# Stacks copied within SBUF, one product for B and C, score products in pairs, further banks for two tiles, a new order, no unread products

**Profile.** The page is one execution under the profiler, slowest core; times in us unless marked ns, Lnnn a source line. Parts: engine busy times, 40 slices in busy tenths (PEclk is TensorE's granted clock), DMA queues, the critical chain, the costliest instruction groups (busy, mean ns, idle before and its releaser), DMA issues.

```text
span 937.0 us, 20807 instructions
## 1 busy us (share of the span) xinstructions
PE 862.4 (92%) x8161; PEld 569.5 (61%) x8161; DVE 614.4 (66%) x2022; ACT 527.6 (56%) x942; POOL 219.0 (23%) x305
## 2 busy tenths in 40 slices
PE   5898999999998999999989999999998999998996
PEld 2446747677664556756766557656675576743565
DVE  5766586674868854687855776666787656654334
ACT  3453644555676598767385544856355546653552
POOL 2333243113122003331042204231045131100000
PEclk9999999999999999999999999999999999998799
DMA  9200113032032001032002400040202111220000
GB/s 318 91 1 13 35 42 73 3 91 70 1 93 81 11 1 35 3 80 67 3 3 69 103 11 3 2 111 4 68 14 60 23 35 35 69 69 14 1 1 23
DMA packets 23277, 42.88 MB, mean 46 GB/s; under 512 B 2814, under 2 KB 16652, under 8 KB 21388
## 3 DMA queue, kind: packets, MB, share of 16 engines
q1 hardware_dynamic: 23180, 41.55, 16.0%
HBM read 26.60 MB, written 14.68 MB: 44 GB/s over the span
## 4 chain that ended last, share of the span: by engine, by line
PE 57%; DVE 18%; ACT 12%; issue 10%; POOL 3%; DMA 0%; POOLq 0%; DVEq 0%; ACTq 0%
PE bank L874 8%; PE bank L887 8%; PE bank L666 6%; PE bank L685 5%; PE bank L473 4%; PE bank_heads L820 3%; PE bank L468 3%; PE bank L609 3%; PE bank L806 2%; DVE st L928 2%; DVE sm L921 2%; PE bank L697 2%; PE bank_mamba L473 2%; POOL sm L1596 1%; ACT PT L1533 1%
## 5 line engine op out<-in xcount | busy, mean ns | idle before, releaser
L1596 POOL TENSOR_TENSOR sm<-sm,neg_half 128x4 f32<-128x4 f32 x56 | 59.9, 1069 | 539.0 <-DVE sm L942 520.2
L1554 ACT ACTIVATE HF<-bank,w_columns 128x512 f32<-128x512 f32 x96 | 65.6, 686 | 80.3 <-PE bank L874 79.8
L874 PE MATMUL bank<-T,w_we 128*128 128x512 f32 x192 | 103.2, 624 | 5.3 <-ACT HF L1554 5.1
L887 PEld LDWEIGHTS bank<-w_we,HF 128*128 128x128 f32 x768 | 91.7, 192 | 16.1 <-issue 15.4
L887 PE MATMUL bank<-w_we,HF 128*128 128x128 f32 x768 | 94.1, 276 | 0.2 <-DVE R L1365 0.2
L1533 ACT ACTIVATE PT<-bank 128x512 f32<-128x512 f32 x128 | 74.1, 596 | 28.2 <-PE bank L806 25.5
L921 DVE TENSOR_REDUCE sm<-bank 128x4 f32<-128x512 f32 (+1 forms) x104 | 64.9, 644 | 34.5 <-PE bank_heads L781 15.5
L1365 DVE SCALAR_TENSOR_TENSOR R<-bank,sm,R 128x128 f32<-128x128 f32 x192 | 53.9, 342 | 42.7 <-PE bank L887 42.7
L1615 POOL TENSOR_SCALAR PT<-w_shapes,sm 128x128 f32<-128x128 f32 x128 | 53.4, 436 | 99.6 <-DVE sm L1060 73.3
L666 PE MATMUL bank<-A,w_w 128*128 128x128 f32 x512 | 72.3, 284 | 4.7 <-ACT HT L1489 2.4
L666 PEld LDWEIGHTS bank<-A,w_w 128*128 128x128 f32 x512 | 62.4, 191 | 19.2 <-ACT HT L1489 9.1
(11 more groups left out here) (224 smaller groups left out, 1788.1 us busy)
## 6 DMA issues: line engine op xcount, KB each, us to landing
KS<-k_parts SPq DMA_DIRECT2D x16, 384.0 KB, 6.3
QS<-q_parts SPq DMA_DIRECT2D x16, 384.0 KB, 5.3
w_w<-in_w_w SPq DMA_DIRECT2D x2, 2048.0 KB, 12.1
k_parts<-PT SPq DMA_DIRECT2D x16, 256.0 KB, 2.9
q_parts<-HT SPq DMA_DIRECT2D x8, 384.0 KB, 2.6
A<-in_x SPq DMA_DIRECT2D x8, 256.0 KB, 3.0
CT<-in_ctxT SPq DMA_DIRECT2D x8, 256.0 KB
A<-in_ctx SPq DMA_DIRECT2D x8, 256.0 KB, 3.4
```

Of the source, the lines that this page charges most:

```text
L874: mm(bank[g][0][:], wt["we1"][:, e, f * P:(f + 1) * P], flat(T[g]), start=True, stop=True).then_inc(counted["e_up"][g], 1)
L887: last = mm(bank[g][1][:, b * P:(b + 1) * P], HF[e % 2][g][:, f, b * P:(b + 1) * P], wt["we2"][:, e, f, :], start=(f == 0), stop=(f == FT1 ...
L1554: act.activation(HFW[g][:, 2 * (e % 2) + f, :], bank[g][0][:], ACT.Gelu, bias=col["b1"][:, n:n + 1]).then_inc(counted["e_act"][g], 1)
L1596: pool.tensor_tensor(sm[6][g][:, first:first + GB], sm[7][g][:, 0:GB], neg_half[:], ALU.pow)\
```

**Timings so far.**

| what | value |
|---|---|
| median of three runs | 938.64 us (933.24 to 938.66) |
| profiled execution | 938.78 us, its span 937.0 us |
| TensorE (PE) busy | 862.4 us, 92% |
| TensorE weight load (PEld) busy | 569.5 us, 61% |
| VectorE (DVE) busy | 614.4 us, 66% |
| ScalarE (ACT) busy | 527.6 us, 56% |
| GpSimd (POOL) busy | 219.0 us, 23% |
| granted TensorE clock, mean | 0.985 of full |

**Computes.**

```python
# stage 1: Mamba-2 (state 128, 4 heads of 64, conv of 4 taps)
proj = einsum('bld,pd->blp', rmsnorm(x), in_proj_w)   # z, x_ssm, Bm, Cm, dt_raw
h = h * dA_t + dtx_t * B_t;  y_t = einsum('bhpn,bhn->bhp', h, C_t)     # scan over time
# stage 3: expert choice, 8 experts, hidden 512
h = gelu(einsum('nekd,edf->nekf', xin, w1)); h = einsum('nekf,efd->nekd', h, w2)
# stage 5: cross-attention, 16 heads of 8
q, k, v = query @ Wq.T + bq, ctx @ Wk.T + bk, ctx @ Wv.T + bv
out = softmax(q k^T / sqrt(8)) v @ Wo.T + bo
# stage 6: 6 experts, top 2, hidden 256
h = gelu(x @ W1[e] + b1[e]); y = h @ W2[e] + b2[e]; out = sum_e combine[e] * y[e]
```

**Patch.**

- q and k parts are copied straight from their SBUF tiles into the stacks, one transfer per slot and half (12 for q and 12 for k of a tile, 64 rows of 1 KB each) instead of 4 + 3 transfers to device memory and 2 + 2 back; the heads' columns are reordered to suit.
- B^T C is formed from one product with the weight W_B^T W_C, made once on TensorE; one 512-wide product and one eviction per tile go.
- The weights' score products are issued for both halves of the rows alternately, into two banks, in steps of eight instead of four.
- Tile 7 uses a shared bank in turn with its own for the first and for the second product of stage 6, tile 0 one for the first product of stage 3.
- The turns of every engine are new; TensorE's hold no `h` and `m` any more. The last 70 or so of TensorE's turns are all tile 7's.

```diff
-                wide(g, 0, wt["inT"][:, 512:640], t, "m_b")
+                if number(i, g) == 0:
+                    mm(bank[g][0][:, 0:P], wt["bc"][:, 1, :], wt["bc"][:, 0, :], start=True, stop=True)\
+                        .then_inc(gram_weight, 1)
-            def m_c(i, g):
-                pe.wait_ge(*at(i, g, "m_b_sb"))
-                wide(g, 0, wt["inT"][:, 640:768], flat(T[g]), "m_c")
+            def m_bc(i, g):
+                pe.wait_ge(gram_weight_sb, 1)
+                wide(g, 0, w_gram[:], flat(T[g]), "m_bc")
...
-                    last = mm(bank[g][1][:, b * P:(b + 1) * P], A[0][g][:, b, :], A[1][g][:, b, :],
+                    last = mm(bank[g][1][:, b * P:(b + 1) * P], T[g][:, b, :], A[1][g][:, b, :],
...
+        def up_bank(i, g, n):
+            return 3 if number(i, g) == tiles - 1 and n % 2 else 0
+        def down_bank(i, g, e):
+            return 2 if number(i, g) == tiles - 1 and e % 2 == 0 else 1
+        def choice_bank(i, g, e):
+            return 2 if number(i, g) == 0 and e % 2 else 0
...
-            def stack_q(i, g):
-                stacks_read(i, g)
-                sp.wait_ge(q_out[g], i * 48 + 48)
-                qd = q_parts[g].rearrange("s (d j r) n -> (s d) j r n", d=HD, j=2)
-                for j in range(2):
-                    sp.dma_start(stacks(i, g)[0][64 * j:64 * j + KROWS], qd[:, j])\
-                        .then_inc(stack_in[number(i, g) % SETS], 16)
+            def to_stack(stack_, part, slots, i, g):
+                for slot in slots:
+                    for j in range(2):
+                        sp.dma_start(stack_[64 * j + HD * slot:64 * j + HD * slot + HD], part[64 * j:64 * j + 64])\
+                            .then_inc(stack_in[number(i, g) % SETS], 16)
+            def stack_q(part):
+                slots = {"h": (0, 1, 2), "m": (3, 4), "l": (5,)}[part]
...
             def x_weights(n):
-                b, s, j = n // 4, n % 4 // 2, n % 2
-                rows = slice(64 * j, 64 * j + SROWS)
+                b, s = n // 2, n % 2
...
-                    if n >= 2:
-                        pe.wait_ge(counted["x_p"][g], nth(i, g, "x_p", n - 2))
+                    else:
+                        pe.wait_ge(counted["x_p"][g], nth(i, g, "x_p", 2 * n - 1))
                     for m in range(4):
-                        last = mm(bank[g][n % 2][:, m * P:(m + 1) * P], k_set[rows, 4 * s + m, b * P:(b + 1) * P],
-                                  q_set[rows, 4 * s + m, b * P:(b + 1) * P], start=True, stop=True)
+                        for j in range(2):
+                            rows = slice(64 * j, 64 * j + SROWS)
+                            last = mm(bank[g][j][:, m * P:(m + 1) * P], k_set[rows, 4 * s + m, b * P:(b + 1) * P],
+                                      q_set[rows, 4 * s + m, b * P:(b + 1) * P], start=True, stop=True)
...
-            def filler(k, last_read):
-                def step(i, g):
-                    if k in shared:
-                        pe.wait_ge(*at(*shared[k], last_read))
-                    mm(bank[0][k][:], dense[:, 0:P], dense, start=True, stop=True)
...
-                x_max(3), x_max(4), x_max(5), x_max(6), x_max(7), x_nmt, x_weights(0), x_weights(1), x_values(0),
-                x_weights(2), x_values(1), x_weights(3), x_values(2), x_weights(4), x_values(3), x_weights(5),
+                x_max(3), x_max(4), x_max(5), x_max(6), x_max(7), x_nmt, x_weights(0), x_values(0), x_weights(1), x_values(1), x_values(2), x_weights(2), x_values(3),
```

More of the change, by code:

```diff
@@ L41 @@
 SROWS = KROWS + 2
+N_STACK = 16 * 2 * 2 * SLOTS
 SETS = 2
@@ L52 @@
     "shapes": "shapes columns",
-    "mamba": "inT dtT",
+    "mamba": "inT bc dtT",
     "rows": "rows",
@@ L85 @@
            "x_at_sb n4_row2 n4_row3 e_xt_sb e_gt_sb e_exp e_ct_sb n5_row2 n5_row3",
-    "mamba_pe": "m_xt m_xs0 m_b m_xs1 m_c m_dtt m_dt m_gram m_z0 m_xhr0 m_xhr1 m_z1 m_out0 m_out1",
+    "mamba_pe": "m_xt m_xs0 m_xs1 m_bc m_dtt m_dt m_gram m_z0 m_xhr0 m_xhr1 m_z1 m_out0 m_out1",
     "mamba_dve": "m_stats m_moments m_sq m_ms m_norm0 m_norm1"
@@ L110 @@
 COUNTED = {"m_rd": GB, "m_seg": GB, "m_yb": GB, "m_l": GB, "m_mix": GB, "f_up": NE0, "f_act": NE0, "f_down": 4,
-           "x_a": 2 * GB, "x_amax": 4 * GB, "x_b": 4 * GB, "x_p": 4 * GB, "x_pv": 4 * GB,
+           "x_a": 2 * GB, "x_amax": 4 * GB, "x_b": 2 * GB, "x_p": 4 * GB, "x_pv": 4 * GB,
            "e_up": NE1 * FT1, "e_act": NE1 * FT1, "e_down": NE1, "e_acc": NE1 - 1}
@@ L129 @@
-        "mm5576m765655677655675755765755576675566766566m66mmm66666666mmm66666666mmm66666667mmm767mmm7mmm7mmm7mmm7"
-        "mmm7mmmmm76mm677mm777777mmmmm7767777677776677777777mmm77777777766766mm66767mm76766mmm7767766777677766777"
-        "677767767"
+        "00001000122000000000000111011000111010101111000110122202201000200000201001001022012110022102101002100000"
+        "11112212010201010101010210212101000100012000200020001000100020000100221110001021100001000120002000220012"
+        "01121002102122121231233323213323211131113311131113311311311233111311131231123232121123123211321121131331"
@@ new lines @@
+        "13121112111321321233132323233324344432434443223224322444322244222442224422242224223223422343432324223343"
+        "22432232242442242322223422432344323424343444354555435455545334335335433343533553335533345533353333455334"
+        "54453435334454335433433535533534333435334543554345354545554656665645666544654464465546446444664446444566"
+        "44464444566445565645464455654465445446466446454445464465465654564656566675677765767776565575655677555755"
+        "57755577555775557655556577567676565755667655765565575775575655576555756775675767677767676777677666666666"
@@ L132 @@
+        "76667666666766677666676677766767666666676766767676767676766676777777777777777777777777777777777777777777"
+        "77777777"
     ),
     "dve": (
-        "00110000000000100020020000102101011100100101101000100001100111112112221221200002112102200101220220010111"
-        "11002122220000012200200000000022021122112222121211002121100011100022112211011111121011111201220202200203"
-        "32233333331133311233321333231331322322222223221232321331333333331333111114424424444422424443344334442434"
@@ L137 @@
[L137 to L140, removed]
+        "00121000200001000002000000000111111011100110011011001000000110202112222222100110011221020100120110011001"
@@ new lines @@
+        "10122122000000020020000000022211211222100100112021011022120220201120011211111011100110311131133333333223"
+        "32233333333313123112122321332212233132133133332212233122223132211221224422244444444443344433444444422432"
+        "23323434243323344243244423444244333243333342333223253353355555555555445544555555353543344345453544344553"
+        "54355355455354454345444434445334364464466666666666655565666666466454455456564655456646554664666564665554"
+        "65555655455445547755577777777776677667777777557765566567675766566775765775776777567665766566766565566666"
@@ L141 @@
+        "6777777776676677677667677677777677767777777666667777777777777777"
     ),
     "act": (
[L143 to L146, removed]
@@ L147 @@
-        "33333355555365655665666656444466564554466444544564454644644445666464646544446646544564544444646666476677"
-        "67767767777676677775575566777675575675555577767555555557675677765777575757577557757557555755576675676666"
-        "666665666666666777677776776777777777767676666777667767767677776677777667"
+        "00010010002120002000001111000101110110110010022220001002210001001220012021000211021100002111111121221212"
+        "00100100010020001001000210002102200010000101001002002020202220232332333332131323112111331131112311311111"
@@ new lines @@
+        "12321332311132113121212133313111111133331343344344344324242434223422443224222422222223234324434224232242"
+        "32323244424222222424444254544555455453535533343355433453335343533333435435545335343353434343555353333335"
+        "35555365665566566564646645446644554464445644644444546546656446454464545454666464444446466664767667776776"
+        "75757756555566775555577556755555567657767557565575656567575775555557577777777577667766666766766676666676"
+        "6667667677666666666666667777777777777777767777777777777777777777"
@@ L150 @@
     ),
     "pool": (
-        "00100010200110111022011222000022121111021222203323331333314324444343433442554554554334455534656665566646"
-        "56547765777767677666577777567767"
+        "01200000001111101102222021000221120101103323323331212233214434444343243334425555554553444453665666655664"
+        "55664577777677675666775777676777"
     ),
     "sp": (
-        "01020000000111111122222210322143333333342544444443655555545766666667777777556677"
+        "01000000021011111013212222221423333332343445444436545555554676666667777777665577"
@@ L157, with turns @@
     ),
 }
-def turns(engine, steps, fillers):
+def turns(engine, steps):
     done = {}
[L164 to L168, removed]
+    for tile in map(int, TURNS[engine]):
         n = done.get(tile, 0)
```

(90 more changed lines are left out.)

47 lines of the change are left out of this document (9 added, 38 removed), and 1 row of the table SEQUENCES.

**Outcome.** Change in run time: +1.7%.

The changed kernel takes 951.35 us (median of 4 runs, 948.88 to 953.06) beside 935.94 us for the kernel before in the same set of runs: ratio 1.0168, 95% interval 1.0112 to 1.0223. It is slower by 1.7%, and the whole interval lies above 1. The profiled execution took 952.07 us.

What follows compares the result with a forecast made beforehand. TensorE was taken as the bound, about 94% busy outside the ends. B and C 7, score pairs 15, unread products 7, copies and banks 5: 34 us off, so about 905 us, between 872 and 940.

Steps and rivals of the forecast that it cites:

- a gain of 5 us: q and k copies, tile 7's second half, tile 0's expert stage: one hop fewer and further banks together save 5 us.
- Real TensorE work taken out comes off the time nearly one for one: Outside the first and last tens of us, TensorE is about 94% busy, so real work removed there shortens the time.
- 22 of the forecast's 34 us: TensorE's work cut: 7 us for one B and C product in 8 tiles, 15 us for alternating score products.
- 7 us off for 69.5 us of them: Unread products, 44.5 and 25.0 us, mostly fill TensorE's gaps; only 7 us counted as standing ahead of ready work.
- strongest way to the other side: Thin start and end: lower clock for 100 us or more costs 50 us, about 955 us; slower by over 1%: 0.13.
- The 0.54 us for four score products: Line 806's score products with weights, from the chain of waits: 128 x 0.54 = 69 us in all.
- The 15 us taken for the pairs: Line 806's scores in alternate halves: 9 us by busy time, up to about half of 69 us; 15 taken.

**Why the prediction was wrong.**

The forecast was 905 us (872 to 940), against a measured 951.35 us beside 935.94 us: a gain of 3.6% foretold, a loss of 1.7% measured.

**The main cause of the loss is the direct copies of q and k into the stacks.** With the way through device memory put back and all else as changed, the kernel took 930.62 us (ratio 0.9938): the copies cost 21 us, more than the whole loss. The forecast had them as part of a gain of 5 us, since they save a hop. That step failed by its sign. Hops were counted, and not how long a tile's q takes to arrive: 14.0 us from first issue to first score product with twelve direct copies, 10.7 us with the hop. TensorE waited 31.2 us for the q stack in seven tiles, where the kernel before has a single wait of 0.8 us. In the old order the scores began 13.7 us after the first q transfer anyway, so the direct copies alone cost that kernel only 1.1%; the new order asks for them sooner. The delay is in the transfer and not in the issue alone, since a quarter of the bytes in as many copies (a probe that leaves the rest of the q stack old) brought 915.54 us. Behind a wait of 5.4 us TensorE also runs at half rate, 2.07 us for the pair of products that took 1.12 us ahead of it. How much of the 21 us is this and how much the delay was not parted, since the hop's shorter waits are followed by half rate as well.

**"Real TensorE work taken out comes off the time nearly one for one" failed.** This carried 22 of the forecast's 34 us. The cut itself was about as large as forecast: with one product for B and C and the scores in pairs on the kernel before, TensorE's busy time fell by 25 us (862.4 to 837.1). The time did not fall; it rose to 942.33 us, ratio 1.0068. Busy for 92% of the span was read as the bound, but what came free turned into waits: those for ScalarE's exponentials alone grew from 3.9 to 16.1 us, since a pair waits for both of the last two exponentials. The one product without the pairs was no faster either (940.93 beside 933.57 us). Both were run in the old order; in the new one the cut was not measured by itself. The Trainium skill, page "Trainium Kernel Development and Optimization", section "Performance Expectations", calls matmul busy time a bad metric for how close a kernel is to its limit, because matmuls are pipelined. That it is a bad metric agrees with this case, where 25 us less of it left the time 0.7% longer; the reason that the traces show here is the waits.

**The unread products were priced on the wrong side.** The forecast took 7 us off for 69.5 us of them. Taken out of the kernel before alone they cost 2.8% (962.80 us): the time at half clock rose from 28 to 123 us, and the products that are read from 793 to 837 us of busy time. The forecast's strongest way to the other side named this mechanism, with half rate in the thin stretches at the start and the end, and it is real in the old order. In the changed kernel the clock is low too, and the products that are read take 802 us of busy time, more than the 793 us of before, though about 25 us of them were cut. What that cost in time was not isolated. Twenty unread products in each wait for the q stack brought the clock to 1.00 from 200 to 800 us and took 14 us off between tiles 1 and 6 of the profiled execution, but only 2 us off the whole (951.35 to 949.39 us). Filling the end with unread products took its clock from 0.77 to 1.00 and nothing off the time (933.54 beside 930.62 us), but there the unread products stood themselves on the chain of work that ended last, for 11.3 us. So putting unread products back at these two places does not win the loss back, as putting the hop back does.

**One number was read from the wrong clock.** The 0.54 us for four score products, from a stretch at half rate, made line 806's work 69 us; at full rate the chain of waits shows 0.34 us for four in the kernel before, 43.5 us in all:

```profile
857.17 0.34 PE bank L806 x4
```

The 15 us taken for the pairs was low beside the 24 us that the group's busy time lost, but in the old order none of it reached the time.

What is left open: the new order and the further banks were not run apart. With the copies undone, the rest of the change is at 0.9938 of before, though the work cut alone is at 1.0068 and the removal of the unread products alone at 1.0280, so, if these effects add up, the order and the banks together give back what the others lose; how it is shared between them was not measured. Nor was the end of the new order taken apart: at tile 6's last copy into the stack the changed kernel is 3 us ahead of the kernel before (806.1 beside 809.2 us), and from there to the end it takes 144 us beside 128. It has more left to do there (984 of TensorE's products beside about 850 that are read), and TensorE's clock is 0.83 beside 0.91. With the hop put back this end is as long, 144 us; all of the gain lies ahead of it.

**What to carry to other kernels.**

Before a transfer on the path is replaced, take the time from its first issue to its last landing, not the number of hops: twelve small copies to 8 partitions each landed later here than three large writes and two large reads, though they move half the bytes. A busy share near 90% on one engine does not make its work the bound: ask which wait would end last once the work is gone, and whether a pairing gives up a double buffer. A low granted clock matters only where the engine's rate is on the path; fill the stretch once, and look at the stretch as well as the whole time, and whether the filling has itself come onto the chain of work that ends last. And take a duration only from a row whose clock you know.

**What the runs showed that was not expected.**

- Twelve copies of 64 KB into 8 partitions each ran at about one copy per microsecond (mostly 50 to 110 GB/s, the DMA engines busy for five to six tenths), two transfers of 384 KB into 48 partitions at up to 295 GB/s.
- An issue of such a copy held the queue for 613 ns whether it moved 16 or 64 KB.
- A TensorE wait of 5.4 us was followed by half rate (2.07 instead of 1.12 us for the same pair of products) in tile after tile, and twenty unread products in it kept the clock at 1.00. With the stack landing as late, that alone shortened the period from tile to tile from 109.8 to 106.9 us.
- One wide product and one eviction less per tile made the old kernel slower, 940.93 beside 933.57 us, with tile 0 late by 4 us already; why is open.
